# A new order of calls and banks behind the first layer's head loop of a four-layer attention stack

**Profile.** The page is one execution under the profiler, slowest core; times in us unless marked ns, Lnnn a source line. Parts: engine busy times, 40 slices in busy tenths (PEclk is TensorE's granted clock), DMA queues, the critical chain, the costliest instruction groups (busy, mean ns, idle before and its releaser), DMA issues.

```text
span 221.5 us, 5026 instructions; the slowest of 8 cores (220.7 to 221.5 us)
## 1 busy us (share of the span) xinstructions
PE 206.9 (93%) x1956; PEld 168.1 (76%) x1956; DVE 144.1 (65%) x292; ACT 131.9 (60%) x379; POOL 113.6 (51%) x113
## 2 busy tenths in 40 slices
PE   7989999999999999998999999999798999999970
PEld 3678889898898988986877788995556987676750
DVE  1269856657467754235989864237997424999973
ACT  3377978797877659211999975262897425144420
POOL 7037895959587164112499873035201310676731
PEclk9999999999999999999999999999999999999996
DMA  5765659457650000007950000000000000000000
GB/s 126 221 169 208 179 192 207 145 120 260 201 192 3 0 1 4 0 0 243 293 225 3 0 4 0 3 1 0 0 3 3 0 0 3 0 3 3 1 27 24
DMA packets 5975, 17.00 MB, mean 77 GB/s; under 512 B 832, under 2 KB 2880, under 8 KB 5312
## 3 DMA queue, kind: packets, MB, share of 16 engines
q1 hardware_dynamic: 5952, 16.68, 25.2%
HBM read 16.41 MB, written 0.26 MB: 75 GB/s over the span
## 4 chain that ended last, share of the span: by engine, by line
PE 66%; DVE 17%; ACT 6%; DMA 4%; POOL 3%; issue 2%; POOLq 0%; SPq 0%; DVEq 0%; ACTq 0%
PE ps_w L455 6%; PE ps_t L553 6%; PE ps_t L542 5%; PE ps_s L752 5%; PE ps_t L638 4%; DMA w_raw<-w_dram 4%; PE ps_w L498 4%; PE ps_s L520 4%; DVE probs L1211 4%; PE ps_w L743 3%; PE ps_w L575 3%; DVE negmax L1221 3%; PE ps_s L743 3%; PE ps_s L691 3%; PE ps_w L659 2%
## 5 line engine op out<-in xcount | busy, mean ns | idle before, releaser
L1864 POOL TENSOR_TENSOR probs<-probs,rsum 128x1024 f32<-128x1024 f32 (+1 forms) x16 | 29.2, 1843 | 21.2 <-DVE rsum L1071 21.0
L1677 ACT ACTIVATE probs<-probs,negmax 128x256 f32<-128x256 f32 (+1 forms) x64 | 25.9, 449 | 9.9 <-DVE negmax L1221 9.5
L1618 ACT ACTIVATE probs<-ps_s,negmax 128x256 f32<-128x256 f32 x64 | 29.7, 487 | 3.5 <-DVE negmax L1066 2.1
L1888 POOL TENSOR_SCALAR var_eps<-mv 128x1 f32<-128x1 f32 (+1 forms) x10 | 2.8, 279 | 46.0 <-DVE mv L1169 44.2
L1221 DVE TENSOR_REDUCE negmax<-probs 128x4 f32<-128x512 f32 (+1 forms) x40 | 26.1, 673 | 0.2
L1880 POOL TENSOR_TENSOR probs<-probs,negmax 128x512 f32<-128x512 f32 x16 | 16.3, 1039 | 14.0 <-DVE negmax L1221 14.0
L638 PE MATMUL ps_t<-ident,probs 128*128 128x128 f32 x160 | 22.5, 279 | 0.1
L638 PEld LDWEIGHTS ps_t<-ident,probs 128*128 128x128 f32 x160 | 17.4, 141 | 6.3 <-issue 4.3
L1066 DVE TENSOR_REDUCE negmax<-ps_s 128x4 f32<-128x1024 f32 x15 | 17.7, 1215 | 4.9 <-PE ps_s L520 4.9
L1871 POOL TENSOR_TENSOR probs<-probs,rsum 128x512 f32<-128x512 f32 x16 | 16.3, 1039 | 7.6 <-DVE rsum L1248 7.5
L1093 DVE COPY pt<-ps_t 128x512 f32<-128x512 f32 x16 | 10.9, 684 | 11.2 <-PE ps_t L542 11.2
(11 more groups left out here) (174 smaller groups left out, 566.2 us busy)
## 6 DMA issues: line engine op xcount, KB each, us to landing
m_w<-wm_dram SPq DMA_DIRECT2D x2, 2048.0 KB, 12.8
w_raw<-w_dram SPq DMA_DIRECT2D x7, 512.0 KB, 5.7
wv_raw<-w_dram SPq DMA_DIRECT2D x8, 256.0 KB, 4.1
a_w<-wa_dram SPq DMA_DIRECT2D x2, 1024.0 KB, 7.5
row<-rows_dram SPq DMA_DIRECT2D x1, 1376.0 KB, 8.7
a_w<-wa_dram SPq DMA_DIRECT2D x1, 704.0 KB, 9.3
w_raw<-w_dram SPq DMA_DIRECT2D x2, 256.0 KB, 4.7
wo<-wo_t_dram SPq DMA_DIRECT2D x1, 512.0 KB, 5.4
```

The source lines that it names most:

```text
L1618: ins = nc.scalar.activation(probs[:, slot, j * LEN:(j + 1) * LEN], ps_s[:, n % 2, h, it * LEN:(it + 1) * LEN], ACT.Exp, bias=negmax[:, sl ...
L1677: ins = nc.scalar.activation(part, part, ACT.Exp, bias=negmax[:, n % 4, j:j + 1], scale=1.0, accum_out=psum_row[:, n % 4, j:j + 1] if laye ...
L1864: nc.gpsimd.tensor_tensor(pv, pv, rsum[:, n % 4, first:4].unsqueeze(2).broadcast_to(list(pv.shape)), ALU.mult).then_inc(probs_ready, 1)
```

**Timings so far.**

| | us |
|---|---|
| time, median of 3 runs | 224.84 (224.82 to 225.48) |
| the profiled execution's own time | 223.28 |
| its span on the slowest core | 221.5 |
| TensorE busy | 206.9 (93%) |
| VectorE busy | 144.1 (65%) |
| ScalarE busy | 131.9 (60%) |
| GpSimd busy | 113.6 (51%) |
| spans of the 8 cores | 220.7 to 221.5 |

**Computes.**

```python
# layer 0: 16 heads of 64 features, 256 positions
h = Wq[i] @ z + Wi[i] @ u                  # per half of the positions
q, k, v = split(h)
x = layernorm(Wo @ (softmax((q + r_w_bias)ᵀ k * 64**-0.5) @ v) + bo + z)
# layer 1: 16 heads of 16 features, 128 queries, 256 keys (context and x), mask
a = rmsnorm(softmax(mask(q k / 16)) @ v @ out_w + out_b + x) * w
x = gelu(a @ mlp_w1 + b1) @ mlp_w2 + b2 + x
# layer 2: 16 heads of 16 features, 128 keys of the context, mask
a = softmax(mask(q(layernorm(x)) k / 4)) @ v @ cproj_w + cproj_b + x
x = a + gelu(layernorm(a) @ fc_w + fc_b) @ proj_w + proj_b
# layer 3: 32 query heads of 8 features on 8 key/value heads, additive mask
x = layernorm(softmax(q k * 8**-0.5 + mask) @ v @ Wo + bo + x) * gamma + beta
```

**Modification.** No call of the later layers and no size is new. The lists of TensorE, VectorE, ScalarE and GpSimd behind the first layer's loop are put in another order, the table gives most of their products other banks, and a few calls ahead of the loop and in its tail change places too. In layer 3 the pairs of score units (0, 0) and (0, 1), (0, 2) and (0, 3), and (1, 1) and (1, 2) follow each other in TensorE's list before and after; a unit takes two of the four row groups of 32. The core of the diff:

```diff
@@ -97,20 +97,20 @@
     + [(use, bank) for m in range(RAW, PAIRS) for use, bank in ((f"q0_{m}", 0), (f"k0_{m}", 1), (f"v0_{(m - 1) // 2}_{(m - 1) % 2}", 0))]
     + [(f"v0_{GROUPS - 1}_1", 0)]
 
-    + [("acc_0", 1), ("acc_1", 0), ("k1_0", 2), ("q1_0", 4), ("s1_0_0_0", 2), ("s1_0_0_1", 3),
-       ("s1_0_1_0", 0), ("s1_0_1_1", 1), ("v1_0", 4), ("k2", 0), ("s1_0_2_0", 3), ("s1_0_2_1", 1),
-       ("x1_0", 4), ("q1_1", 2), ("k1_1", 0), ("s1_0_3_0", 1), ("s1_0_3_1", 4), ("s1_1_0_0", 2),
-       ("s1_1_0_1", 1), ("s1_1_1_0", 3), ("s1_1_1_1", 0), ("s1_1_2_0", 4), ("s1_1_2_1", 2), ("v1_1", 0),
-       ("s1_1_3_0", 3), ("s1_1_3_1", 4), ("o1_0", 4), ("k3", 0), ("v3", 0), ("x1_1", 0), ("in1_0", 4),
-       ("o1_1", 3), ("a1_0", 0), ("b1_0", 3), ("in1_1", 0), ("y1_0", 4), ("a1_1", 3), ("b1_1", 0),
-       ("l2in_0", 2), ("y1_1", 4), ("q2_0", 0), ("s2_0_0_0", 1), ("s2_0_0_1", 2), ("v2", 0),
-       ("s2_0_1_0", 1), ("s2_0_1_1", 4), ("l2in_1", 3), ("q2_1", 2), ("s2_1_0_0", 1), ("s2_1_0_1", 3),
-       ("s2_1_1_0", 4), ("s2_1_1_1", 3), ("o2_0", 0), ("in2_0", 3), ("a2_0", 1), ("o2_1", 3), ("b2_0", 2),
-       ("y2_0", 3), ("in2_1", 1), ("a2_1", 2), ("l3in_0", 3), ("q3_0", 0), ("b2_1", 1), ("s3_0_0_0", 4),
-       ("s3_0_0_1", 3), ("s3_0_1_0", 0), ("s3_0_1_1", 2), ("y2_1", 1), ("s3_0_2_0", 0), ("s3_0_2_1", 3),
-       ("s3_0_3_0", 1), ("s3_0_3_1", 2), ("l3in_1", 4), ("q3_1", 4), ("s3_1_0_0", 1), ("s3_1_0_1", 0),
-       ("s3_1_1_0", 2), ("s3_1_1_1", 3), ("s3_1_2_0", 0), ("s3_1_2_1", 1), ("s3_1_3_0", 3), ("s3_1_3_1", 2),
-       ("o3_0", 3), ("o3_1", 2)])
+    + [("acc_0", 1), ("acc_1", 0), ("q1_0", 4), ("k1_0", 3), ("k2", 4), ("s1_0_0_0", 1), ("s1_0_0_1", 2),
+       ("s1_0_1_0", 0), ("s1_0_1_1", 3), ("v1_0", 4), ("s1_0_2_0", 1), ("s1_0_2_1", 2), ("k1_1", 0),
+       ("x1_0", 3), ("q1_1", 4), ("s1_0_3_0", 0), ("s1_0_3_1", 1), ("s1_1_0_0", 2), ("s1_1_0_1", 4),
+       ("v1_1", 1), ("s1_1_1_0", 0), ("s1_1_1_1", 2), ("s1_1_2_0", 4), ("s1_1_2_1", 3), ("s1_1_3_0", 0),
+       ("s1_1_3_1", 4), ("k3", 0), ("o1_0", 4), ("x1_1", 2), ("v3", 3), ("in1_0", 2), ("o1_1", 1),
+       ("a1_0", 0), ("b1_0", 2), ("in1_1", 4), ("y1_0", 1), ("a1_1", 2), ("b1_1", 4), ("l2in_0", 0),
+       ("y1_1", 2), ("q2_0", 1), ("s2_0_0_0", 4), ("s2_0_0_1", 3), ("s2_0_1_0", 2), ("s2_0_1_1", 0),
+       ("v2", 4), ("l2in_1", 1), ("q2_1", 3), ("s2_1_0_0", 3), ("s2_1_0_1", 4), ("s2_1_1_0", 1),
+       ("s2_1_1_1", 0), ("o2_0", 4), ("in2_0", 3), ("a2_0", 2), ("o2_1", 0), ("b2_0", 3), ("y2_0", 2),
+       ("in2_1", 3), ("a2_1", 4), ("l3in_0", 0), ("q3_0", 2), ("b2_1", 3), ("s3_0_0_0", 2), ("s3_0_0_1", 0),
+       ("s3_0_1_0", 4), ("s3_0_1_1", 1), ("y2_1", 3), ("s3_0_2_0", 4), ("s3_0_2_1", 1), ("s3_0_3_0", 0),
+       ("s3_0_3_1", 2), ("l3in_1", 3), ("q3_1", 3), ("s3_1_0_0", 0), ("s3_1_0_1", 3), ("s3_1_1_0", 1),
+       ("s3_1_1_1", 3), ("s3_1_2_0", 4), ("s3_1_2_1", 0), ("s3_1_3_0", 3), ("s3_1_3_1", 4), ("o3_0", 3),
+       ("o3_1", 0)])
 
 
 def xattn_stack(nc, x, ctx_in, ctx_t, mask1, mask2, mask3, w0, wo0_t, wa1, wm1, wa2, wm2, wa3,
...
@@ -889,45 +889,45 @@
             out0(6, 7, 1)
             out0(2, 3, 1)
             out0(7, PAIRS, 1)
+            q1(0)
             k1(0)
-            q1(0)
+            keys2()
             scores(1, 0, 0)
             scores(1, 0, 1)
             v1(0)
-            keys2()
             scores(1, 0, 2)
+            k1(1)
             x1(0)
             q1(1)
-            k1(1)
+            turn(1, 0, 0, (0,))
...
@@ -944,19 +944,19 @@
             q2(0)
             outer(1, 1, 1)
             scores(2, 0, 0)
+            scores(2, 0, 1)
             values_in2()
-            scores(2, 0, 1)
             l2in(1)
+            turn(2, 0, 0, (0,))
             q2(1)
             turn(2, 0, 0, (1,))
-            turn(2, 0, 0, (0,))
             scores(2, 1, 0)
-            turn(2, 0, 1, (0,))
             values(2, 0, 0)
             turn(2, 0, 1, (1,))
+            turn(2, 0, 1, (0,))
             scores(2, 1, 1)
+            turn(2, 1, 0, (0,))
             values(2, 0, 1)
-            turn(2, 1, 0, (0,))
             turn(2, 1, 0, (1,))
             out_product(2, 0)
             values(2, 1, 0)
...
@@ -981,21 +981,21 @@
             outer(2, 1, 1)
             scores(3, 0, 2)
             scores(3, 0, 3)
+            turn(3, 0, 0, (1,))
             l3in(1)
-            turn(3, 0, 0, (1,))
             turn(3, 0, 0, (0,))
             q3(1)
-            turn(3, 0, 1, (0,))
             turn(3, 0, 1, (1,))
             scores(3, 1, 0)
+            turn(3, 0, 1, (0,))
             values(3, 0, 0)
             values(3, 0, 1)
             turn(3, 0, 2, (1,))
             turn(3, 0, 2, (0,))
             scores(3, 1, 1)
             scores(3, 1, 2)
+            turn(3, 0, 3, (0,))
             turn(3, 0, 3, (1,))
-            turn(3, 0, 3, (0,))
             values(3, 0, 2)
             values(3, 0, 3)
             turn(3, 1, 0, (1,))
...
@@ -1400,9 +1400,9 @@
             copy_pt(TAIL + 3)
             moments0(0)
             apply0(0)
-            moments0(1)
             copy_q1(0)
             spread_q1(0)
+            moments0(1)
             apply0(1)
             scaled(1, 0, 0, (0,))
             scaled(1, 0, 0, (1,))
...
@@ -1475,31 +1474,32 @@
             normalize2(0)
             copy_l2in(0)
             copy_q2(0)
+            copy_v3()
             add_mlp(1, 1)
             moments2(1)
             scaled(2, 0, 0, (0,))
             scaled(2, 0, 0, (1,))
             row_max(2, 0, 0, (0,))
+            scaled(2, 0, 1, (0,))
             normalize2(1)
             row_max(2, 0, 0, (1,))
-            scaled(2, 0, 1, (0,))
             copy_l2in(1)
+            copy_v2()
             row_max(2, 0, 1, (0,))
-            copy_v2()
             copy_q2(1)
             scaled(2, 0, 1, (1,))
             row_max(2, 0, 1, (1,))
             scaled(2, 1, 0, (0,))
...
@@ -1518,34 +1518,34 @@
             scaled(3, 0, 0, (0,))
             scaled(3, 0, 0, (1,))
             row_max(3, 0, 0, (0,))
+            row_max(3, 0, 0, (1,))
             scaled(3, 0, 1, (0,))
             scaled(3, 0, 1, (1,))
-            row_max(3, 0, 0, (1,))
+            row_max(3, 0, 1, (0,))
             add_mlp(2, 1)
-            row_max(3, 0, 1, (0,))
             row_max(3, 0, 1, (1,))
             scaled(3, 0, 2, (0,))
             copy_l3in(1)
+            row_max(3, 0, 2, (0,))
             scaled(3, 0, 2, (1,))
             scaled(3, 0, 3, (0,))
-            row_max(3, 0, 2, (0,))
             scaled(3, 0, 3, (1,))
             row_max(3, 0, 2, (1,))
...
             gelus(1, 1, 0)
             gelus(1, 1, 1)
             exps(2, 0, 0, (0,))
             exps(2, 0, 0, (1,))
+            copy_turned(2, 0, 0, (0,))
             exps(2, 0, 1, (0,))
-            copy_turned(2, 0, 0, (0,))
             copy_turned(2, 0, 0, (1,))
             exps(2, 0, 1, (1,))
+            exps(2, 1, 0, (0,))
             copy_turned(2, 0, 1, (0,))
             copy_turned(2, 0, 1, (1,))
-            exps(2, 1, 0, (0,))
             exps(2, 1, 0, (1,))
-            exps(2, 1, 1, (0,))
             copy_turned(2, 1, 0, (0,))
             copy_turned(2, 1, 0, (1,))
+            exps(2, 1, 1, (0,))
             exps(2, 1, 1, (1,))
             copy_turned(2, 1, 1, (0,))
             copy_turned(2, 1, 1, (1,))
...
@@ -1977,25 +1974,29 @@
             normalize1(1, 3, 0)
             normalize1(1, 3, 1)
             inverse(0, 1, EPS1, ms_ready, 1)
+            spread_k2(1, 0)
+            spread_k3(0)
             residuals1(1)
             inverse(1, 1, EPS1, ms_ready, 1)
+            spread_k2(1, 1)
+            spread_k2(0, 0)
             inverse(0, 1, EPS2, var_ready, V2)
-            spread_k3(0)
+            spread_k2(0, 1)
+            residual2(0)
             inverse(1, 1, EPS2, var_ready, V2)
-            spread_k3(1)
-            residual2(0)
-            spread_k2(1, 1)
             residual2(1)
             inverse(0, 1, EPS2, var_ready, V3)
             inverse(1, 1, EPS2, var_ready, V3)
             residual2_m(0)
             residual2_m(1)
-            residual3(0)
             shift(3, 0, 0, 0)
             shift(3, 0, 0, 1)
+            spread_k3(1)
             shift(3, 0, 1, 0)
             shift(3, 0, 1, 1)
             shift(3, 0, 2, 0)
+            residual3(1)
+            residual3(0)
             shift(3, 0, 2, 1)
             shift(3, 0, 3, 0)
             shift(3, 0, 3, 1)
```

More of the change, by code:

```diff
@@ L597, in _ @@
             piece0("q", 2)
+            turn0(1)
             piece0("k", 2)
-            turn0(1)
             for m in range(1, PAIRS - 2):
@@ L857, in _ @@
             pe.wait_ge(wa3_loaded, 16)
-            values0(TAIL - 2)
             pe.wait_ge(ctx_loaded, 16 * B)
             pe.wait_ge(pads_set, 3)
+            values0(TAIL - 2)
             values0(TAIL - 1)
+            pe.wait_ge(ones_set, 4)
             scores0(TAIL + 2)
             scores0(TAIL + 3)
-            pe.wait_ge(ones_set, 4)
             turn0(TAIL)
@@ L872, in _ @@
```

(155 more changed lines are left out.)

**Effect.** Faster: a run takes 1.0% less time than it did.

| | before | after |
|---|---|---|
| time, median of 4 runs each, side by side, us | 225.16 (224.82 to 226.34) | 222.78 (222.08 to 223.83) |
| ratio after to before | | 0.990, 95% interval 0.9866 to 0.9934 |
| the profiled execution's own time, us | 223.28 | 222.08 |
| its span on the slowest core, us | 221.5 | 220.3 |

The account below looks back on a forecast made before the run. TensorE was taken to bound the kernel up to about 190 us, VectorE behind that. Gains of 0.9 + 0.4 + 0.3 + 0.6 = 2.2 us, less 0.3 us, left 1.9 us: 222.9 us, range 221.0 to 224.9.

Parts of the forecast that it names:

- the 0.9 us wait in layer 1: Head of layer 1: the first score unit's wait for the spread queries goes, for a gain of 0.9 us.
- two waits of layer 2: Layer 2 on TensorE: 0.4 us gained of the 1.0 us turned-input wait, 0.3 us of the 0.7 us turned-probabilities wait.
- a maximum that moves into VectorE's idle time in layer 3: Layer 3: one maximum moves ahead of the addition at 189.88 us, fills idle time and shortens VectorE's tail by 0.6 us.
- the banks which let the fourth score unit of layer 3 run beside the third: Layer 3: they shorten TensorE's work where VectorE has a backlog, so by themselves they pay nothing.
- the new order ahead of the first layer's loop: Ahead of the first layer's loop: no gain counted; TensorE was taken to bound the loop, busy 66.51 of 67.00 us.
- - 0.3: New bank waits and GpSimd's spreads between two normalizations may take 0.3 us back from the gains.

**Why the prediction was right in its number and wrong in most of its terms.**

The main cause of the gain is the head of layer 1, the order of the calls around its first score units, which no longer makes TensorE pause for 0.88 us ahead of the first score unit. With that head alone put back, the changed kernel's ratio to the kernel before was 1.0006 (0.9978 to 1.0034) and not 0.990: within 0.6 us, the whole gain of 2.4 us was gone. The head acts in two ways. It shortens layer 1 up to its first MLP product by 1.07 us on every core at the full clock (36.94 to 35.87 us), and it removes what brings on a low clock: in the profiled executions of kernels with the pause, 4 cores of 24 fell to half of TensorE's clock 2.0 to 2.5 us behind it, and needed 1.7 us more (38.26 against 36.57 us, 38.60 against 36.94 us); without the pause none of 40 cores did in that stretch. The time is that of the slowest of eight cores, so a clock that falls on one of them costs the whole execution. Filling the pause with two useless products in the kernel before gained 1.1 us (ratio 0.9952, 0.9924 to 0.9979) with every stretch of a core at the full clock as long as before. Executions in which no core was late (more than 0.9 us above the kernel's median core) took 223.66 us before and 223.64 us with the pause filled; those with a late core took 225.15 us before and were 18 of 22 there, but 3 of 12 with the pause filled. In the changed kernel the two executions of four with no late core took 222.08 and 222.19 us, 1.5 us less than 223.66 us, which is the shorter work of a core at the full clock (1.4 us by its stretches). The rest of the measured 2.4 us, about 1 us, fits late cores that became rare, 3 of 32 and not 35 of 176; four executions alone would not show that, and it rests on the filled pause, which gained 1.1 us by nothing else.

The granted clock went between 1.00 and 0.50 here, that is 2.4 and 1.2 GHz. The Trainium skill's page TensorE: Matmul & The Clock Gate, Part 1: The HAM clock gate, says that a monitor sets the clock by how busy the engine has been, with these two levels, and that the number of products run at the low level varies from run to run of the same kernel. The traces agree with the two levels, 0.50 and 1.00 where a stretch lies wholly in one, and with the variation: the same pause of 0.88 us was followed by the low level on 4 cores of 24.

Point by point:

- The prediction said that closing the 0.9 us wait in layer 1 gives 0.9 us. The wait did close, and the first two score units came to overlap as well, which had not been foreseen: at the third unit TensorE was 9.30 - 7.70 = 1.60 us ahead, counted from the first projection (0.88 us of the wait and 0.64 us of the overlap are in it). At the MLP 0.70 us were left. Work added to the changed kernel tells who holds it back: 0.80 us more on ScalarE made the stretch 0.52 us longer, 0.87 us more on TensorE only 0.10 us. ScalarE's copy of layer 2's keys, which moved ahead of its packed exponentials into idle time, fits the 0.70 us, but it was not undone alone. The step that failed is that a closed wait is worth its length; it was 0.70 us on this path, and about 1 us more through the clock, a term that the prediction did not have.
- It counted 0.7 us from two waits of layer 2 (1.0 us for the second batch's turned input, 0.7 us for the turned probabilities). The first shrank to 0.2 us and the second went, but waits of 0.5 us for the queries and of 0.4 us for turned probabilities are new and others grew: the waits that TensorE's timeline shows from 150 to 170 us add up to 2.05 us and not 2.29 us, and the stretch from the MLP of layer 1 to that of layer 2 became 0.11 us longer. The step that failed is to count waits that shrink without the ones behind them.
- It counted 0.6 us from a maximum that moves into VectorE's idle time in layer 3, since VectorE was busy only 9.21 of 15.00 us there. Nearly all of that idle time lay ahead of layer 3's first scores, where the maximum could not go: from the first scaling on VectorE was idle 0.28 us ahead of the addition. Moved in the kernel before without the rest of layer 3's order, the maximum made the time from the second MLP product of layer 2 to the end 0.21 us longer.
- It said that the banks which let the fourth score unit of layer 3 run beside the third pay nothing. With that bank alone taken back in the changed kernel, the same stretch to the end was 0.65 us longer, because VectorE waited 0.83 us and not 0.19 us for a turn that TensorE does behind the pair. So this statement was wrong. Read together, the two runs say that maximum and banks belong together: the addition may come later only because no unit waits for it any more. Together with the rest of the new order they gave 0.28 us.
- It left out the new order ahead of the first layer's loop, since TensorE was busy 66.51 of 67.00 us in the loop. That order gave 0.54 us put into the kernel before, and 0.55 us in the changed kernel.

By terms, the prediction had 0.9 + 0.4 + 0.3 + 0.6 - 0.3 = 1.9 us; a core at the full clock gained 0.55 + 0.70 - 0.11 + 0.28 = 1.42 us, and the clock, as far as the filled pause tells, the rest. The predicted 222.9 us met the measured 222.78 us by luck: waits of layer 2 counted at 0.7 us gave nothing, and the start and the clock, counted at nothing, gave about 1.5 us.

The Trainium skill's page TensorEngine Tiling (Array Packing), Gotcha 1: PSUM Pressure, says that different row tiles write to different PSUM banks. The layer 3 pair has four row groups and four banks, and took 1.21 us when all four were free and 1.87 us when one was not.

What stays open: how the last 0.37 us of layer 1 are shared between the head and the order behind it, since with the head put back the stretch took 36.94 us and the kernel before needs 36.57 us; how large the clock's share is to better than the 0.5 to 1.7 us of its interval; and how often late cores remain in the changed kernel (3 of 32), since only four of its executions were taken. A fall of the clock at 14 us, told below, is one reason that they do.

**What to carry to other kernels.**

A pause of an otherwise packed TensorE can cost more than its length, through the clock of some of the cores; so compare each core's clock and stretches, and try the pause filled with useless products before moving work around. A bank is part of the order: look at what stands in the list behind the unit that waits for it, and on which engine's path that lies, even where another engine seems to bound. Idle time is only worth filling where the work can already start, and an engine's busy share over a stretch does not tell where its idle time lies.

**What the runs showed of the hardware that had not been expected.**

- A pause of 0.88 us was followed, on 4 cores of 24, by TensorE at a clock of 0.50; on one of them the pause ended at 101.91 us, and the clock was low from 104.4 to 107.8 us. The fall came 2.0 to 2.5 us behind the end of the pause, while TensorE was busy. With the old head in the changed kernel, the value projection then took 3.67 us on such a core and 1.99 us on another.
- Such falls happen at the start too, with the new order there. With only the fourth score unit's bank in layer 3 taken back, TensorE of core 6 waited 0.8 us at 13 us (ScalarE's rounding of weights had waited 0.6 us for their DMA before that), had a clock of 0.50 from 14 to 16 us, and needed 89.60 us and not 87.96 us from the last zero product ahead of the first layer's loop to the first projection of layer 1. Of the 64 profiled cores six waited 0.69 us or more there, and three of these fell; of the other 58 none did. With the old order at the start none of 16 cores waited so long or fell, which is too few to tell whether the new order matters.
- On cores at the full clock, the stretches from layer 1 on repeat within 0.05 us from core to core and from run to run, so that one profile of eight cores tells differences of 0.1 us that timed runs cannot.
